# An attention block on one core: ScalarE makes the normalised input, the temperature's tanh reads PSUM, and the first guess is computed at five spots

### What is the reference?

```python
xn = (x - mean(x)) / sqrt(var(x) + 1e-5)
q, k, v = heads(xn @ Wq + bq), heads(xn @ Wk + bk), heads(xn @ Wv + bv)
qn, kn = q / norm(q), k / norm(k)
temp = sigmoid(xn.mean(axis=1) @ Wt + bt) + 0.5
vals, idx = top_k(einsum('bhqd,bhkd->bhqk', qn, kn) / temp, 64)
attn = scatter(softmax(vals), idx)          # zero outside the 64
out = merge(einsum('bhqk,bhkd->bhqd', attn, v)) @ Wo + bo
gate = sigmoid(xn @ Wg + bg)
result = x + gate * out + (1 - gate) * xn + xn @ sign(Wf).T
```

### Which lines change?

ScalarE makes xn as rstd * x - rstd * mean at the end of step 7, with the bias from two more small operations on GpSimd; VectorE's two operations go. ScalarE's tanh takes the product for the temperature from PSUM (now in column 512, the second bank of the slot), with half the bias as its bias, and VectorE's scaling of it goes. The operations of the first guess stand at (0,1), (0,2), (0,4), (1,4), (2,1) and (3,4) in place of (0,1), (0,4), (1,1) and (1,4), with a semaphore of its own for the product's reader.

```diff
...
         s_base = csig("s_base", front())
-        s_tz = csig("s_tz", front())
         s_texp = csig("s_texp", front())
...
         s_mom = csig("s_mom", front(2))
+        s_prod = csig("s_prod", lambda i: on("front", prev(i)))
         s_t0 = csig("s_t0", lambda i: 2 * on("front", prev(i)))
...
                 return [(s_thrT, 1 + (1 if g == TURN[0] and sets_on(i, TURN[1]) else 0))]
-            return {1: [(s_xnT, 1)], 2: [(s_qkvg, 1)], 3: [(s_base, 1), (s_tz, 1)], 4: [(s_aTc, 1)],
+            return {1: [(s_xnT, 1)], 2: [(s_qkvg, 1)], 3: [(s_base, 1), (s_texp, 1)], 4: [(s_aTc, 1)],
                     5: [(s_part0, 2), (s_rest, 2), (s_gram, 2)], 6: [(s_mom, 2), (s_vg, 1)], 7: [(s_ytaken, 1)]}[g]
...
                             mm = pe.matmul(px[:, t * P:(t + 1) * P], xnT[:, t * P:(t + 1) * P], w_ffn[:, :], start=True, stop=True)
-                        mm = pe.matmul(px[:, S:S + 1], wt_wide[:, :], xsum[:, :], start=True, stop=True)
+                        mm = pe.matmul(px[:, 512:513], wt_wide[:, :], xsum[:, :], start=True, stop=True)
                     if g == 4:
...
                         act.copy(qkvg[:, :, 2 * D:4 * D], px[:, 512:512 + 2 * S].rearrange("p (t c) -> p t c", t=T)).then_inc(s_vg.sem, 1)
+                    if g == 3 and fr:
+                        wait_full(act, i, g, "x")
+                        act.activation(temp_w[:, 1:2], px[:, 512:513], ACT.Tanh, scale=0.5 / S, bias=bias_t[:, 0:1]).then_inc(s_texp.sem, 1)
                     if g == 4 and bk:
...
                         wait(act, s_qkvg, i, 1)
-                        wait(act, s_t0, i, 2 * on("front", prev(i)))
+                        wait(act, s_prod, i, on("front", prev(i)))
                         act.activation(sq[:, :, :], qkvg[:, :, 0:2 * D], ACT.Square).then_inc(s_sq.sem, 1)
...
                                        scale=0.5).then_inc(s_gexp.sem, 1)
-                    if g == 3 and fr:
-                        wait(act, s_tz, i, 1)
-                        act.activation(temp_w[:, 1:2], temp_w[:, 0:1], ACT.Tanh, scale=0.5).then_inc(s_texp.sem, 1)
+                    if g == 7 and on("ln", i):
+                        wait(act, s_rstd, i, 1)
+                        for t in range(T):
+                            ins = act.activation(xn[:, t, :], x_in[:, t, :], ACT.Identity, scale=rstd[:, t:t + 1], bias=rstd_t[:, t:t + 1])
+                        ins.then_inc(s_xn.sem, 1)
                     copy_counts(g)
...
             dve.tensor_copy(wt_wide[:, :], wt_col[:, 0:1].broadcast_to([P, P]))
+            dve.tensor_scalar(bias_t[:, :], bias_t[:, :], 0.5, None, ALU.mult)
             dve.wait_ge(s_wsign, 1)
...
                                           ALU.add).then_inc(s_base.sem, 1)
-                        dve.tensor_scalar(temp_w[:, 0:1], px[:, S:S + 1], 1.0 / S, bias_t[:, 0:1], ALU.mult, ALU.add).then_inc(s_tz.sem, 1)
                     if g == 4 and pos in (0, 1):
...
                         wait(dve, s_mom, i, 0)
-                        chain.add(dve.tensor_reduce(mom2[:, :, :], prod.rearrange("p t (d h) -> p t h d", d=DH), AX.X, ALU.add))
+                        dve.tensor_reduce(mom2[:, :, :], prod.rearrange("p t (d h) -> p t h d", d=DH), AX.X, ALU.add).then_inc(s_prod.sem, 1)
                         chain.add(dve.tensor_tensor(mean2[:], mean[:], mean[:], ALU.mult))
-
-
-                    if (g, pos) == (0, 4):
+                    if (g, pos) == (0, 2):
                         chain.wait()
+                        wait(dve, s_prod, i, 1)
                         chain.add(dve.scalar_tensor_tensor(out=var[:], in0=mom2[:], scalar=Q_SCALE / S, in1=mean2[:], op0=ALU.mult,
                                                            op1=ALU.subtract))
+                    if (g, pos) == (0, 4):
                         chain.wait()
...
                         chain.add(dve.tensor_scalar(dev[:].bitcast(I32), var[:].bitcast(I32), -0.5, ROOT_BITS, ALU.mult, ALU.add))
-                    if (g, pos) == (1, 1):
+                    if (g, pos) == (1, 4):
                         chain.wait()
...
                         chain.add(dve.scalar_tensor_tensor(out=devz[:], in0=mom2[:], scalar=1.5, in1=dev[:], op0=ALU.add, op1=ALU.mult))
-                    if (g, pos) == (1, 4):
+                    if (g, pos) == (2, 1):
                         chain.wait()
                         chain.add(dve.tensor_tensor(dev[:], devz[:], var[:], ALU.mult))
-
+                    if (g, pos) == (3, 4):
                         wait(dve, s_thr, i, 0)
...
                         dve.tensor_scalar(var_eps[:, :], mv[:, :, 1], EPS_LN, None, ALU.add).then_inc(s_var.sem, 1)
-                    if (g, pos) == (7, 5):
-                        if fr:
-                            wait(dve, s_xnT, i, 1)
-                        chain.wait()
-                        wait(dve, s_rstd, i, 1)
-                        for t in range(T):
-                            ins = dve.tensor_scalar(xn[:, t, :], x_in[:, t, :], mv[:, t, 0:1], rstd[:, t:t + 1], ALU.subtract, ALU.mult)
-                        ins.then_inc(s_xn.sem, 1)
 
...
                     ts(rstd_t[:, :], rstd_t[:, :], -0.5, ALU.mult, 1.5, ALU.add)
+                    tt(rstd[:, :], rstd[:, :], rstd_t[:, :], ALU.mult)
+                    tt(rstd_t[:, :], rstd[:, :], mv[:, :, 0], ALU.mult)
                     chain.wait()
-                    pool.tensor_tensor(rstd[:, :], rstd[:, :], rstd_t[:, :], ALU.mult).then_inc(s_rstd.sem, 1)
+                    pool.tensor_scalar(rstd_t[:, :], rstd_t[:, :], -1.0, None, ALU.mult).then_inc(s_rstd.sem, 1)
                 normalise(0, i, on("f", prev(i)) + 1)
```

### What does the profiler show before the change?

One profiled execution on the slowest core, in us unless ns is written; L12 is line 12 of the kernel. 1 busy time (PEld: TensorE's weight loads), 2 busy tenths in 40 slices (PEclk: granted clock), 3 DMA queues, 4 the chain that ended last, 5 costly groups with the idle time before them and its releaser, 6 DMA issues. The chain is left out here.

```text
span 2017.8 us, 69773 instructions
## 1 busy us (share of the span) xinstructions
PE 1595.7 (79%) x21949; PEld 1247.7 (62%) x21950; DVE 1672.7 (83%) x3809; ACT 1526.3 (76%) x2198; POOL 1504.2 (75%) x4113
## 2 busy tenths in 40 slices
PE   2367889989889989999989899889998888766322
PEld 1245677777667767777767777767777767654211
DVE  5321799999999999999999999999999999897555
ACT  2355788888888888888898888888888988653310
POOL 5565788888888888888888888888888888785200
PEclk9855999999999999999999999999999999895555
DMA  1211111111111111111111111111111110000010
GB/s 34 79 56 50 58 50 49 51 46 50 53 53 53 53 53 53 53 41 48 53 52 50 47 48 49 50 53 43 53 53 53 53 53 11 11 8 7 13 57 26
DMA packets 87093, 92.18 MB, mean 46 GB/s; under 512 B 7072, under 2 KB 82400, under 8 KB 82400
## 3 DMA queue, kind: packets, MB, share of 16 engines
q1 hardware_dynamic: 85344, 90.02, 13.1%
q10 hardware_dynamic: 1664, 1.05, 0.2%
HBM read 45.95 MB, written 41.16 MB: 43 GB/s over the span
## 5 line engine op out<-in xcount | busy, mean ns | idle before, releaser
L629 PE MATMUL slot<-q_stack,k_stack 128*128 (+1 forms) x5120 | 816.9, 291 | 192.4 <-DVE mask_d L1201 126.4
L857 ACT ACTIVATE mask_a<-slot 128x1024 bf16<-128x1024 f32 x768 | 764.0, 1025 | 110.0 <-PE slot L629 98.6
L629 PEld LDWEIGHTS slot<-q_stack,k_stack 128*128 (+1 forms) x5120 | 485.2, 100 | 418.9 <-issue 179.1
L1152 DVE MAX8 top<-p_sel 128x8 f32<-128x256 f32 x1024 | 387.4, 419 | 43.0 <-issue 40.3
L1201 DVE TENSOR_SCALAR mask_d<-slot 128x1024 bf16<-128x1024 f32 x256 | 310.8, 1214 | 66.2 <-PE slot L629 64.0
L660 PE MATMUL p_sel<-k_stack,q_stack 128*128 (+1 forms) x1024 | 267.3, 284 | 26.5 <-DVE top L1152 22.4
L663 PE MATMUL p_sel<-neg_ident,mask_d 128*128 128x128 bf16 x2048 | 268.4, 227 | 0.0
L640 PE MATMUL p_cnt<-half_bf,mask_a 128*128 128x1 bf16 x6144 | 232.2, 164 | 14.9 <-ACT mask_a L857 14.3
L640 PEld LDWEIGHTS p_cnt<-half_bf,mask_a 128*128 128x128 bf16 x6144 | 216.9, 97 | 27.4 <-ACT mask_a L857 15.7
L663 PEld LDWEIGHTS p_sel<-neg_ident,mask_d 128*128 128x128 bf16 x2048 | 206.8, 101 | 17.0
L680 PE MATMUL slot<-v_parts,p_hi 128*128 (+1 forms) x2048 | 159.3, 178 | 34.5 <-DVE p_lo L1218 18.5
(11 more groups left out here) (254 smaller groups left out, 3247.2 us busy)
## 6 DMA issues: line engine op xcount, KB each, us to landing
k_stack<-parts_scratch SPq DMA_DIRECT2D x32, 576.0 KB
q_stack<-parts_scratch SPq DMA_DIRECT2D x96, 192.0 KB
parts_scratch<-parts SPq DMA_DIRECT2D x64, 192.0 KB, 2.2
value_scratch<-v_parts SPq DMA_DIRECT2D x32, 200.0 KB, 2.1
q_stack<-thrT SPq DMA_DIRECT2D x320, 12.0 KB
x_in<-in_L_attn_x SPq DMA_DIRECT2D x32, 128.0 KB, 2.2
base_scratch<-base_r SPq DMA_DIRECT2D x32, 128.0 KB, 1.8
gate_scratch<-gate_r SPq DMA_DIRECT2D x32, 128.0 KB, 1.7
```

What stands on the lines that cost most here:

```text
L629: mm = pe.matmul(slot[SLOT[st]][:, hh * 512 + kt * S:hh * 512 + (kt + 1) * S], operand(k_stack, st, h, kt * P, P), operand(q_stack, st, h, ...
L857: act.activation(mask_a[j][:, :, :, :].rearrange("p a t s -> p (a t s)"), slot[SLOT[C[j]]][:, :], ACT.Sign).then_inc(s_mask[j].sem, 1)
L1152: ins = dve.max(top8[gp // 4][:, qt, hp, :], p_sel[:, qt * S:(qt + 1) * S])
```

### What were the times without the change?

| what | us |
|---|---|
| median of 3 runs | 2020.66 (2017.35 to 2023.56) |
| the profiled execution: its own time | 2019.75 |
| the profiled execution: span | 2017.8 |
| busy in the span: PE, DVE, ACT, POOL | 1595.7, 1672.7, 1526.3, 1504.2 |
| busy from 400 to 1500 us: PE, DVE, ACT, POOL | 992.45, 1020.37, 968.65, 925.46 |
| exact pass: first and last L1263 (2 a head, 8 in all) | 1930.6, 2000.5 |

### Faster or slower?

About level: a run takes 0.33% less time than it did.

| what | before | after |
|---|---|---|
| median, us | 2020.66 (2016.76 to 2023.56, 5 runs) | 2012.75 (2012.13 to 2014.20, 5 runs) |
| ratio to before | | 0.9967, interval 0.9952 to 0.9982 |
| profiled execution: time, span, us | 2019.75, 2017.8 | 2014.20, 2012.4 |

0.33% of 2020.66 us is 6.7 us (the medians are 7.9 us apart), where 15.7 us were forecast. The exact pass is out of the question: it again has 8 of its last operation, so four heads.

What follows compares the result with a forecast made beforehand. VectorE, with TensorE's waits for its masks, was taken to set the pace. Gains of 0.8 us less ScalarE's 0.2 us gave 0.6 us a pass, 18 us in 30 passes, cut to 15: 2005 us, 1984 to 2026.

Steps and rivals of the forecast that it cites:

- xn off VectorE: End of a pass: two xn operations, 0.60 us, leave VectorE; given 0.1 us because VectorE then waits 0.43 us for scores.
- The temperature's operation: VectorE's 0.21 us scaling goes; it lies between other work and was counted in full, 0.2 us a pass.
- The 0.27 us wait for dev: VectorE's wait for its own dev ahead of the guess goes; counted in full, 0.25 us a pass.
- a third of the 0.8 us of moved work: Guess's var operation (0.5 us) and last two (0.3 us) move ahead of waits of 0.72 and 0.97 us; 0.25 us counted.
- The 0.72 us wait: VectorE's wait ahead of which the guess's var operation, priced at 0.5 us, was to be placed.
- ScalarE's pair: End of a pass: two 128x128 activations, about 0.5 us, mostly hidden by a 0.63 us TensorE wait; 0.2 us cost.
- The var operation ahead of p_lo: Guess's var operation, 0.5 us, put ahead of a 0.72 us wait; counted a third, as it delays p_lo for TensorE.
- The ways to the other side: Two ways to a slower kernel, either giving about 2030 us; slower had a chance of 0.15.
- One more head in the exact pass: xn rounds differently and one more head falls into the exact pass, 23.3 us each; about 2030 us.
- ScalarE's added work: ScalarE's 0.5 us delays the first masks of every pass, 16 us; about 2030 us.

### Why was the prediction too high?

The direction was right, and 2012.75 us lies in the range, but by the ratio only 6.7 us of the forecast 15.7 us came. The gain of the kernel is that of the guess's new places, which alone measured 0.9929 of the kernel before, 14.3 us. The main cause of the measured outcome is that making xn on ScalarE takes a part of this back: with xn alone put back on VectorE the changed kernel took 2006.14 us, against 2012.94 us for the changed kernel run again beside it (0.9923 and 0.9964 of the kernel before). Beside this, the going of the temperature's operation brought next to nothing.

Two terms of the sum were therefore mis-sized. For xn the prediction had a gain of 0.1 us a pass and a cost of 0.2 us, in 30 passes 3 us against the change, and 6.8 us were measured. For the temperature's operation it had 0.2 us in full, 6 us, and its own step stayed as long; the guess alone and the guess with the temperature's change measured 0.9929 and 0.9923 (not run beside each other, medians 3.8 us apart). Point by point (p_lo is the low half of the masked weights, and step 0 the first of a pass's eight):

- **xn off VectorE, 0.1 us a pass of 0.6 us.** That the freed time is worth nearly nothing is right. The last step stayed at 7.10 us, and the wait of the next mask for TensorE grew from 0.43 to 0.75 us. Wrong is that no loss on VectorE was set against it: see the point on what was missing.
- **The temperature's operation, 0.21 us in full.** Wrong. The step that held it is 6.61 us with and without it; it ends in a wait for TensorE, 0.97 us before and 0.66 us after, when the guess's last operations stand there. Some 6 us of the forecast (0.2 us in 30 passes) went here. A saved operation counts only if no wait of its own engine follows before the next mark; this was applied to xn and not to it.
- **The 0.27 us wait for dev, and a third of the 0.8 us of moved work: 0.5 us a pass, 15 us.** Right in sum, as the guess alone measured 14.3 us, but the parts were wrong, so that is in part luck. Step 1 gave 0.92 us at full clock. The 0.72 us wait into which the var operation was to go exists only in passes where TensorE's granted clock had fallen; at full clock it is 0.06 us (MAX8 comes 3.67 us behind the mask in the one and 3.02 us in the other). The row was read from one pass, of the kind with the lower clock. And the var operation was priced at 0.5 us: it took 0.49 us in its old place, 0.19 us in the new one, and the operation that followed it there went from 0.26 to 0.55 us, so about 0.3 us of it was no work that could be moved.
- **ScalarE's pair, 0.2 us a pass against us.** Too small in size (0.89 us for the pair, 0.5 us forecast) and too large in effect: added to the kernel before with nothing taken away it measured 1.0008. Its wait of 0.63 us for TensorE shrank to 0.36 us, and the exponentials behind that wait start 2.59 us after the first mask in both kernels. From the Trainium skill, "ScalarE: Activation LUTs", section "What ACT_TABLE_LOAD costs", an estimate of 186 + 2 x 93 + 0.833 x 128 = 479 ns follows for one activation with two pointer operands; the trace has 505 ns.
- **What was missing: who is held by whom.** VectorE's p_lo reads two tensors of SBUF, and while it runs GpSimd's operations stand (u_e 1.32 us in place of 0.34 us); if GpSimd is first, p_lo stands. The timeline of the kernel before had it already. The Trainium skill, "SBUF — State Buffer", section "Who interferes with whom", has the rule: a VectorE instruction with two SBUF inputs contends with a GpSimd instruction that reads SBUF, the ports that the two share are an exclusive lock, and the order of issue decides which of them blocks. The trace agrees in both orders. In the changed kernel both start within 0.01 us of each other, p_lo was the one held in all 23 middle passes, and took 0.48 us more (1.71 for 1.23 us). With xn alone put back on VectorE it was held in 3 of 23 passes, and a steady pass takes 52.73 us in place of 52.95 us, which is 5.3 of the 6.8 us.
- **The var operation ahead of p_lo, counted as a gain.** With it alone put back behind p_lo, p_lo was held in none of the 23 passes: a pass at full clock fell from 52.85 to 51.93 us. But TensorE's clock fell at the beginning of 17 of the 23 passes there, and those became no shorter (53.17 us, 53.09 in the changed kernel), so the mean steady pass went only from 53.02 to 52.89 us. That kernel took 2008.37 us, 0.9907 of a kernel before that took 2025.58 us beside it; the medians say 4.4 us less than the changed kernel and the ratios 12 us, and which of them is nearer is open.
- **The ways to the other side.** One more head in the exact pass did not come about, and ScalarE's added work by itself costs nothing (1.0008). The second of these was put at about 2030 us like the first, but 16 us on top of 2005 us are 2021 us.

Not settled is why xn on ScalarE costs time. It does so in three pairs: alone 0.7%, alone with GpSimd's added operations moved 0.4%, within the change 0.4%. In the fourth, with the var operation behind p_lo in both, no loss shows (2008.37 us with xn on ScalarE and 2008.87 us with it on VectorE, not run beside each other). ScalarE's work alone (1.0008) and GpSimd's alone (0.9997) cost nothing, and TensorE first reads xn 5.8 us or more after it is written, which leaves VectorE's shifted times and whom they meet; that is an inference, as no run shifted VectorE's times and nothing else. Within the change the profiles fit it (step 0). For xn alone they show (53.45 - 53.31) x 24 = 3.4 us (an operation of step 2 takes 0.46 in place of 0.20 us where the clock fell) of a median that is 14 us up, and the same 3.4 us of 7.3 us with GpSimd's added operations moved. The held p_lo is not the whole account either: the guess alone, at 0.9929, has it in all 23 passes and the same mean pass (52.95 us) as the changed kernel when run again. The profile of the guess alone is shorter mainly where the stages run out: one pass there took 47.36 us, and 53.16 and 51.75 us in the two profiles of the changed kernel, where TensorE's clock fell in more of its steps. Whether that is the kernel's or the execution's was not tried.

### What carries over to other kernels?

Before work is moved into a wait, look at that wait in several passes: one that exists only when TensorE's clock has fallen is no room. Time saved on a busy engine counts only up to the next operation that waits for another engine. And where VectorE reads two SBUF tensors in a long operation beside a busy GpSimd, a small shift of either can decide which of the two is held (here 0.05 us between their starts), so look at both engines' operations around the new start.

### What did the runs show of the hardware?

- Which of two engines starts first, by 0.01 to 0.05 us, goes with whether VectorE loses 0.48 us (p_lo 1.71 us) or GpSimd 1.0 us (r_eq 1.66 us in place of 0.63 us), and it repeats pass after pass: p_lo is held in 23 of 23 passes, in two profiles, and in 3 of 23 with xn back on VectorE.
- TensorE's granted clock fell to half at the beginning of 15 of 23 passes of the kernel before, around the first scores. What it costs depends on the rest: step 0 went from 6.27 to 7.51 us before, and only from 7.10 to 7.18 us after, where p_lo is held in both kinds of pass.
- Taking 0.6 us of work from the busiest engine and giving 0.9 us to one on which it costs nothing by itself (with two small operations on GpSimd, which cost nothing either) made the kernel 0.7% slower.
